# Graph convolution with layer norm: GpSimd's two operations per graph taken over by ScalarE, the residual in four wide operations, and a new order of the work

### What is the reference?

```python
# x (8, 2048, 64), adj W (8, 2048, 2048), U (2048, 16), float32
Ws = 0.5 * (W + swapaxes(W, -1, -2))
A = sigmoid(U @ U.T)
K = Ws * A[None, :, :]
deg = maximum(K.sum(axis=-1), 1e-12)
d = rsqrt(deg)
K = K * d[:, :, None] * d[:, None, :]
y = w_scale * einsum('bnm,bmc->bnc', K, x)
z = x + y
out = (z - mean(z)) / sqrt(var(z) + 1e-5)      # over the 64 channels
```

### What does the change do?

GpSimd's two operations per graph are gone. In their place ScalarE gets, per graph but the last, 16 operations that sum z (`means`), and 16 that apply scale and shift (`normalise`); the squares take the mean as their bias. The residual is two multiplies and two adds of 512 columns. The multiply by A is one operation per row of tiles (16 a graph, not 24). The orders change as well: TensorE finishes a graph's products and turned result before it begins the next graph's chunks; the loads of W run up to four pieces ahead of those of the transpose in the queue; the small steps of a scale chain stand together and at other pieces; each root on ScalarE stands right behind the last turned chunk of its block's diagonal; at the start U comes in four loads, and 8 of the 40 pieces of A are made after the first chunks.

```diff
+    ORDER = [("chunk", 0, 9), ("turn", 0, 2), ("chunk", 0, 2), ("turn", 0, 2), ("chunk", 0, 2), ("turn", 0, 2),
+             ("chunk", 0, 2), ("turn", 0, 2), ("chunk", 1, 7), ("turn", 1, 2), ("chunk", 1, 2), ("turn", 1, 2),
+             ("chunk", 1, 2), ("chunk", 2, 3), ("turn", 1, 2), ("chunk", 2, 2), ("turn", 1, 1),
+             ("chunk", 2, 2), ("chunk", 3, 3), ("turn", 1, 1), ("turn", 2, 8), ("turn", 3, 6), ("y", 0, 1), ("turn", 3, 2), ("y", 1, 1)]
+    left = [list(chunks) for chunks in CHUNKS]
+    CHUNK_ORDER = [(I, *left[I].pop(0)) for kind, I, n in ORDER if kind == "chunk" for _ in range(n)]
...
+    LAST_CHUNK = [max(n for n, k in enumerate(CHUNK_ORDER) if k[0] == I) for I in range(S)]
+    MEANS_AFTER = {LAST_CHUNK[1]: range(0, S // 2), NCH - 1: range(S // 2, S)}
+    SQUARES_AFTER = {NCH - 1: range(S)}
+    LEAD = 4
+    SCALE_AT = {0: (0, 9), 1: (0, 18), 2: (1, 0), 3: (1, 2)}
+    RESIDUAL_AT = 12
...
+    EARLY = 32
+    LATE = (3, 4)
...
+            def load_w(g):
+                b, t = g // NP, PIECES[g % NP][0]
+                if b:
+                    sp.wait_ge(product_done, turn_at(b - 1, t // S, t % S, 1) + 1)
+                    if t < S:
+                        sp.wait_ge(kt_ready, LAST_CHUNK[t // S] + (b - 1) * NCH + 1)
+                sp.dma_start(row_piece(g % NP), packed(adj, g)).then_inc(piece_in[g % NP], 16)
+            ahead = 0
+            for g in range(B * NP):
+                while ahead < B * NP and ahead <= g + min(LEAD, g // S):
+                    load_w(ahead)
+                    ahead += 1
+                if RING_FREE[g]:
+                    sp.wait_ge(sum_done, RING_FREE[g])
+                sp.dma_start(ring_piece(g), packed(adj_t, g)).then_inc(piece_in[g % NP], 16)
...
-                pe.wait_ge(k_up, b * NP + BLOCK_PIECES[I])
+                pe.wait_ge(k_up, b * NT + (I + 1) * S)
...
-                pe.wait_ge(k_low, chunk_at(b, I, I, S - 1) + 1)
-                if 2 * m < I:
-                    pe.wait_ge(k_low, chunk_at(b, min(I - 1, 2 * m + 1), I, S - 1) + 1)
+                pe.wait_ge(k_low, b * NCH + ROWS_TURNED[I] + 1)
...
             for b in range(B):
-                for I in range(S):
-                    stage(b, I)
...
+                chunks = list(CHUNK_ORDER)
+                turns = [list(TURNS[I]) for I in range(S)]
+                for kind, I, n in ORDER:
+                    for _ in range(n):
+                        if kind == "chunk":
+                            turn_tiles(b, *chunks.pop(0))
+                            if b == 0 and NCH - 1 - len(chunks) in LATE:
+                                for k in late_outer(NCH - 1 - len(chunks)):
+                                    outer(k)
+                        elif kind == "turn":
+                            product(b, I, *turns[I].pop(0))
+                        else:
+                            transpose_y(b, I)
...
+            def times_a(b, t):
+                dve.wait_ge(sum_done, b * NP + LAST_PIECE[t] + 1)
                 if b == 0:
-                    dve.wait_ge(a_ready, A_READY[p])
-                nc.vector.scalar_tensor_tensor(row_piece(p), row_piece(p), 1.0, a_piece(p), ALU.mult, ALU.mult,
-                                               accum_out=part[:, t, k:k + 1]).then_inc(k_up, 1)
+                    dve.wait_ge(a_ready, A_READY[t])
+                nc.vector.scalar_tensor_tensor(row(t), row(t), 1.0, a_row(t), ALU.mult, ALU.mult,
+                                               accum_out=part[:, t, 0:1]).then_inc(k_up, 1)
 
             def rsqrt_step(k, square, root_in, to, cols, done, step, at):
...
             def residual(b):
                 dve.wait_ge(y_ready, 2 * (b + 1))
                 dve.wait_ge(dw_ready, b + 1)
-                for t in range(NT):
-                    last = residual_tile(b, t)
+                for m in range(2):
+                    y, cols = y_half(m), halves[m]
+                    nc.vector.tensor_tensor(y, y, dw[:, cols].rearrange("p (h q) -> p h q", h=2).unsqueeze(3)
+                                            .to_broadcast([P, 2, S, C]), ALU.mult).then_inc(y_scaled, 1)
+                for m in range(2):
+                    y, z = y_half(m), xz[:, b % 3, halves[m], :].rearrange("p (h q) c -> p h q c", h=2)
+                    dve.wait_ge(y_scaled, 2 * b + m + 1)
+                    last = nc.vector.tensor_tensor(z, y, z, ALU.add)
                 last.then_inc(z_ready, 1)
-                dve.wait_ge(z_ready, b + 1)
-                nc.vector.tensor_scalar(nmean[:, :], zsum[:, :], -1.0 / C, None, ALU.mult).then_inc(nmean_ready, 1)
 
...
+                    else:
+                        dve.wait_ge(rstd_ready, b + 1)
+                        nc.vector.tensor_tensor(shift[:, :], nmean[:, :], rstd[:, :], ALU.mult).then_inc(shift_ready, 1)
 
...
-                    if 0 <= k < 7 and b - back >= 0:
-                        scale_step(b - back, I, k)
+                for I, (back, at) in SCALE_AT.items():
+                    if p == at and b >= back:
+                        for k in (range(2, 7) if half else range(2)):
+                            scale_step(b - back, I, k)
                 if b and half and p == RESIDUAL_AT:
                     residual(b - 1)
-                k = 2 * (p - NORM_AT) + half
-                if b >= 2 and 0 <= k < 5:
-                    deviation_step(b - 2, k)
+                if b >= 2 and p == NORM_AT:
+                    for k in (range(1, 6) if half else range(1)):
+                        deviation_step(b - 2, k)
 
...
                 sum_piece(b, 0)
                 for p in range(NP):
-                    extra(b, p, 0)
                     if p + 1 < NP:
                         sum_piece(b, p + 1)
-                    times_a(b, p)
+                    extra(b, p, 0)
+                    if p in LAST_PIECE:
+                        times_a(b, PIECES[p][0])
                     extra(b, p, 1)
...
+            def means(b, part_of):
+                act.wait_ge(z_ready, b + 1)
+                for t in range(part_of * S, (part_of + 1) * S):
+                    last = nc.scalar.activation(psY[:, t * C:(t + 1) * C], xz[:, b % 3, t, :], ACT.Identity,
+                                                scale=-1.0 / C, accum_out=nmean[:, t:t + 1])
+                if part_of == S - 1:
+                    last.then_inc(nmean_ready, 1)
             def squares(b, part_of):
-                act.wait_ge(centred, b + 1)
+                act.wait_ge(nmean_ready, b + 1)
                 for t in range(part_of * S, (part_of + 1) * S):
                     last = nc.scalar.activation(psY[:, t * C:(t + 1) * C], xz[:, b % 3, t, :], ACT.Square,
-                                                accum_out=zsq[:, t:t + 1])
+                                                bias=nmean[:, t:t + 1], accum_out=zsq[:, t:t + 1])
                 if part_of == S - 1:
                     last.then_inc(zsq_ready, 1)
+            def normalise(b, part_of):
+                act.wait_ge(shift_ready, b + 1)
+                for t in range(part_of * S, (part_of + 1) * S):
+                    last = nc.scalar.activation(xz[:, b % 3, t, :], xz[:, b % 3, t, :], ACT.Identity,
+                                                bias=shift[:, t:t + 1], scale=rstd[:, t:t + 1])
+                if part_of == S - 1:
+                    last.then_inc(norm_done, 1)
 
             def root_of_var(b):
                 act.wait_ge(var_ready, b + 1)
...
-                    if n == 7:
-                        root_of_deg(b, 0)
+                if b:
+                    drain_y(b - 1, 0)
+                if b >= 2:
+                    for k in range(S // 2):
+                        normalise(b - 2, k)
                 if b:
                     drain_y(b - 1, 1)
-                for n, (J, c) in enumerate(CHUNKS[1]):
-                    mirror(b, 1, J, c)
-                    if n == 0 and b >= 2:
+                for n, (I, J, c) in enumerate(CHUNK_ORDER):
+                    mirror(b, I, J, c)
+                    if b == 0 and n in LATE:
+                        for k in late_outer(n):
+                            sigmoid(k)
+                    if (I, J, c) == (I, I, S - 1) and (b or I):
+                        root_of_deg(b, I)
+                    elif b == 0 and n == LATE[-1]:
+                        root_of_deg(0, 0)
+                    if b >= 2 and n == LAST_CHUNK[0]:
+                        for k in range(S // 2, S):
+                            normalise(b - 2, k)
                         store(b - 2)
-                    if n == 8:
-                        root_of_deg(b, 1)
-                for n, (J, c) in enumerate(CHUNKS[2]):
-                    mirror(b, 2, J, c)
-                root_of_deg(b, 2)
-                for n, (J, c) in enumerate(CHUNKS[3]):
-                    mirror(b, 3, J, c)
-                if b:
-                    squares(b - 1, 0)
-                root_of_deg(b, 3)
```

(97 more changed lines are left out.)

17 lines of the change are left out of this document (4 added, 13 removed).

### Where does the old version spend its time?

One profiled execution on the slowest core, in us unless ns is written; L12 is line 12 of the kernel. 1 busy time (PEld: TensorE's weight loads), 2 busy tenths in 40 slices (PEclk: granted clock), 3 DMA queues, 4 the chain that ended last, 5 costly groups with the idle time before them and its releaser, 6 DMA issues.

```text
span 498.8 us, 7452 instructions
## 1 busy us (share of the span) xinstructions
PE 416.4 (83%) x2128; PEld 200.5 (40%) x2128; DVE 418.7 (84%) x1136; ACT 225.8 (45%) x931; POOL 34.7 (7%) x20
## 2 busy tenths in 40 slices
PE   2996978997899689987899688997899688997950
PEld 1664432543245333543245332543245332543320
DVE  0798879898999979997999979997899979993225
ACT  2677431553446343552446342652536343652532
POOL 0000000010010101010010101010010101010100
PEclk9999998998899899997899898997899998997995
DMA  7999989988899799897999799997999799860011
GB/s 279 405 388 390 340 296 389 386 309 314 302 380 320 292 373 387 309 338 276 341 383 310 299 368 380 332 346 263 353 382 316 291 370 398 312 226 1 0 43 43
DMA packets 58071, 152.54 MB, mean 306 GB/s; under 512 B 6576, under 2 KB 12720, under 8 KB 57904
## 3 DMA queue, kind: packets, MB, share of 16 engines
q1 hardware_dynamic: 55728, 143.16, 78.0%
q10 hardware_dynamic: 2304, 8.91, 4.5%
HBM read 147.85 MB, written 4.19 MB: 305 GB/s over the span
## 4 chain that ended last, share of the span: by engine, by line
DVE 46%; PE 31%; issue 9%; DMA 8%; ACT 5%; DVEq 0%
DVE K L296 18%; PE acc L249 17%; DVE K L303 16%; PE psM L233 8%; DMA L<-in_adj_t_dram 6%; DVE xz L348 5%; ACT low L438 4%; PE acc L224 3%; PE psY L224 2%; DMA low<-in_u_t_dram 2%; DVE xs L340 2%; ACT psY L468 1%; DVE nwt L312 1%; DVE inv L309 1%; PE psY L259 1%
## 5 line engine op out<-in xcount | busy, mean ns | idle before, releaser
L249 PE MATMUL acc<-K,xs 128*64 128x512 f32 x640 | 193.3, 619 | 3.5 <-issue 2.0
L303 DVE SCALAR_TENSOR_TENSOR K<-K,A 128x1024 f32<-128x1024 f32 (+4 forms) x192 | 195.7, 1022 | 0.0
L296 DVE TENSOR_TENSOR K<-K,L 128x1024 f32<-128x1024 f32 (+4 forms) x192 | 173.8, 908 | 15.8 <-DMA L<-in_adj_t_dram 15.4
L249 PE MATMUL acc<-low,xs 128*64 128x512 f32 x384 | 143.3, 697 | 43.9 <-DVE xs L340 43.9
L438 ACT ACTIVATE low<-psM 128x512 f32<-128x512 f32 x192 | 112.2, 596 | 96.6 <-PE psM L233 96.6
L233 PEld LDWEIGHTS psM<-ident,K 128*128 128x128 f32 x960 | 108.3, 145 | 76.2 <-issue 45.5
L233 PE MATMUL psM<-ident,K 128*128 128x128 f32 x960 | 129.4, 285 | 7.9 <-DVE K L303 6.4
L249 PEld LDWEIGHTS acc<-low,xs 128*64 128x64 f32 x384 | 35.9, 155 | 116.1 <-issue 63.4
L438 ACT ACTIVATE K<-psM 128x128 f32<-128x128 f32 (+2 forms) x96 | 36.1, 383 | 97.1 <-PE psM L233 96.4
L249 PEld LDWEIGHTS acc<-K,xs 128*64 128x64 f32 x640 | 49.7, 140 | 62.5 <-issue 59.1
L438 ACT ACTIVATION_READ_ACCUMULATOR low<-psM 128x1 f32 x192 | 39.1, 204 | 0.0
(11 more groups left out here) (37 smaller groups left out, 145.3 us busy)
## 6 DMA issues: line engine op xcount, KB each, us to landing
K<-in_adj_dram SPq DMA_DIRECT2D x40, 448.0 KB, 6.2
L<-in_adj_t_dram SPq DMA_DIRECT2D x40, 448.0 KB, 5.6
K<-in_adj_dram SPq DMA_DIRECT2D x32, 512.0 KB, 5.9
L<-in_adj_t_dram SPq DMA_DIRECT2D x32, 512.0 KB, 4.6
K<-in_adj_dram SPq DMA_DIRECT2D x40, 384.0 KB, 5.1
L<-in_adj_t_dram SPq DMA_DIRECT2D x40, 384.0 KB, 5.6
K<-in_adj_dram SPq DMA_DIRECT2D x40, 320.0 KB, 5.7
L<-in_adj_t_dram SPq DMA_DIRECT2D x40, 320.0 KB, 5.9
```

The source lines that it names most:

```text
L249: last = nc.tensor.matmul(acc[h * C:(h + 1) * C, m * SQ:(m + 1) * SQ], xs[:, I * S + r, :], moving(I, 2 * m + h, r), start=(I == 0 and r = ...
L296: nc.vector.tensor_tensor(row_piece(p), row_piece(p), ring_piece(b * NP + p), ALU.add).then_inc(sum_done, 1)
L303: nc.vector.scalar_tensor_tensor(row_piece(p), row_piece(p), 1.0, a_piece(p), ALU.mult, ALU.mult, accum_out=part[:, t, k:k + 1]).then_inc( ...
```

### How fast was the old version?

| | before |
|---|---|
| median of 3 runs | 495.61 us (494.9 to 497.82) |
| profiled execution, own time | 501.52 us |
| profiled execution, span | 498.8 us |
| TensorE matmul busy | 416.4 us, 83% |
| VectorE busy | 418.7 us, 84% |
| ScalarE busy | 225.8 us, 45% |
| GpSimd busy | 34.7 us, 7% |
| HBM read and written | 147.85 and 4.19 MB |
| ScalarE square of a tile of 128x64 | 212 ns, and 191 ns to read its sum |
| GpSimd multiply by the deviation | 2380 ns, 7 times |

### Did it help?

Slower: a run takes 2.9% more time than it did.

The changed kernel took 511.41 us (median of 4 runs, 510.37 to 513.19) beside 496.72 us for the kernel before on the same chip: a ratio of 1.029, with a 95% interval of 1.023 to 1.036. It is slower, where 459 us was forecast.

The account below looks back on a forecast made before the run. It took VectorE as leading, with TensorE and DMA close behind: 5.5 us less a graph, 38 us in seven graphs, and 3 at the start take 495.6 to about 455; 4 for stalls gives 459 us, range 443 to 480.

Parts of the forecast that it names:

- VectorE leads ... what the change removes lies on VectorE's path: Steady part: VectorE, busy 52.9 of about 57 us a graph, sets the time; removing 7.4 us of its path gains 5.5.
- DMA ... that is 51 us: Loads in the steady part: 19 MB a graph at 371 GB/s take 51 us, so not all the gain arrives.
- Two stretches ... 4.8 us a graph: Chain stretches without a releaser, 2.57 and 2.25 us, read as VectorE held up while GpSimd works: 4.8 us a graph.
- the two terms together: Per graph on VectorE: the 4.8 us of hold-up by GpSimd and the 1.1 us saved on the residual.
- The residual ... 1.1 us: Residual on VectorE: 3.29 us should become 2.2 with four wide operations, saving 1.1 us a graph.
- perhaps 1 us a graph: VectorE's waits for roots: part goes as TensorE and ScalarE reach the chunks sooner, perhaps 1 us a graph.
- 1 to 2 us of new wait: VectorE asks for the variance at piece 6 behind ScalarE's queued sums: about 1 to 2 us of new wait.
- ScalarE's new work ... some 10 us a graph ... so it fits: ScalarE, 25 us busy a graph, gets some 10 us of new work, which was said to fit.
- The end of 54 us stays: Stretch after the steady part: its 54 us were taken as unchanged.
- The divided load of U and the eight postponed pieces of A bring about 3 us: Start of the kernel: U in divided loads and eight pieces of A made later save about 3 us.
- engines waiting for each other in the new order: Graph's end: VectorE and TensorE wait for each other 7 us a graph, giving 502 us; slower by over 1% had 0.05.

### Why was the prediction wrong?

The kernel took 511.4 us, where 459 us was forecast and the kernel before took 496.7.

**What decided the outcome.** The new order of the work. With GpSimd's operations and the tile-by-tile residual put back and the new order kept, the kernel took 517.6 us, 4.1% more than the kernel before; the replacement of GpSimd's operations then brought it down to 511.4. Over the whole run VectorE did 23.8 us less work and stood idle for 36.4 us more: 34.2 us more for the ring's loads, 14.0 more for row sums, 16.6 less for roots. By stretches, from one execution of each kernel, the first graph took 10.5 us more, the seven that follow 3.2 more and the end 2.7 more, while the first sum came 3.8 earlier. The replacement isn't free in itself either: made alone in the order of before, with ScalarE's operations at places of my choice, it cost 12.1 us (509.5 us): the scale and shift stood before the drain of the product, and VectorE waited 31.9 us for the turned result.

**"VectorE leads ... what the change removes lies on VectorE's path": the step that failed.** The prediction took VectorE as the engine that sets the time, subtracted the work taken from it, 7.4 us a graph together with shorter waits for roots, and let 5.5 of them arrive. VectorE's busy time between two starts of graphs did fall, from 52.0 to 48.7 us, and the waits for roots fell by 1.9 us a graph; yet the graph took 57.0 us where it had taken 56.2. In the seven graphs VectorE's waits for loads rose from 6.6 to 35.9 us and those for row sums from nothing to 10.0. The prediction had taken the waits over from the old order, but the change rewrote the order of all queues.

Two waits of similar length now stand at the passage from one graph to the next, and each hides the other. With the loads of W up to four pieces ahead, the last small pieces of the transpose and the first pieces of the next graph come late: 32.6 of the 35.9 us. Without the lead that falls to about 11 us, and VectorE waits instead for block 2's row sums, 26.3 us in place of 1.6. It asks for them at piece 0 of the next graph, while TensorE and ScalarE need 12.6 us from the scaled inputs of block 1 to deliver them. The time hardly moved (510.0 us). Only when, in addition, the two scale chains were moved back by one piece did it fall, to 499.2 us. So the two places together are worth 12.2 us; how much the later chains bring with the lead kept isn't shown.

**"DMA ... that is 51 us": a bound read as the next limit, which was not it.** The prediction let DMA's bytes set a floor of 51 us a graph. (147.85 MB in eight graphs are 18.5 MB and not 19 each, so by its own rate of 371 GB/s the floor is 50.) DMA was fully busy at the passage between graphs (share 1.05, at 416 GB/s, from 175 to 180 us, where a graph ends), and that is where VectorE waited for loads; over a whole graph it was not the limit. With a quarter of the bytes left out the changed kernel still took 504.0 us; 30.4 us of waits for loads went, and 20.6 us of waits for row sums came. With the loads of W not run ahead it took 510.0 us: waits for loads 21.8 us down, for row sums 23.7 up. The larger number in the list of waits was no cause by itself; each time another wait took its place. Why the waits for loads grow again when VectorE asks later (27.8 to 38.4 us) isn't shown: during its wait of 4.7 us for row sums the loads went on at 367 to 371 GB/s, and they nearly stopped (52 GB/s) only some 2 us after it.

**"Two stretches ... 4.8 us a graph": right in kind, too large.** The prediction read two stretches of the chain without a releaser, 2.57 and 2.25 us, as VectorE held up by GpSimd. GpSimd does hold VectorE. In the kernel before, the multiply by A of 896 columns took 2.79 us beside GpSimd's operation (VectorE and GpSimd in the timelines of the kernel before):

```profile
161.98 2.79 DVE L303 SCALAR_TENSOR_TENSOR K<-K,A 128x896 f32<-128x896 f32 x1
```
```profile
161.35 2.48 POOL L540 TENSOR_TENSOR xz<-xz,nmean 128x1024 f32<-128x1024 f32 x1 [16.94 <-DVE nmean L358]
```

The 33 others of 896 columns took 1.08 to 1.09 us. All 13 multiplies that ran beside a GpSimd operation were lengthened like this, two in a graph. The hold was 1.7 us, 3.4 us a graph; the prediction took the chain's unexplained stretch of 2.57 us whole, though it held the multiply's own time. The Trainium skill, in SBUF — State Buffer, Who interferes with whom, says that a VectorE instruction with two SBUF inputs contends with a GpSimd instruction that reads SBUF. By that rule, the trace agrees: both inputs of the multiply lie in SBUF. In the new order the whole replacement was worth 10.5 us in seven graphs, 1.5 us each, not the 5.9 us of the two terms together.

**"The residual ... 1.1 us" and "perhaps 1 us a graph" for roots: about right.** The four wide operations of the residual took 2.40 us (L381 and L386 in the chain of waits) against 3.29, so 0.9 us.

VectorE's waits for roots fell in the seven graphs from 17.4 to 3.8 us, 1.9 a graph. The "1 to 2 us of new wait" for the variance didn't come in them; it came once, at the end, with 5.7 us.

**"ScalarE's new work ... some 10 us a graph ... so it fits": the size about right, the conclusion wrong.** ScalarE's busy time per graph rose from 25.4 to 36.6 us, and room in its total didn't help: with nearly all of the new sums and of the scale and shift left out the kernel took 499.6 us, 11.8 less. In the profiled execution the seven graphs were 7.8 us shorter, where this work stands before turned tiles and the drain of the product, and the end 4.9 us.

**"The end of 54 us stays": missed.** The prediction left the stretch after the steady part as it was. The last but one graph's 16 scale-and-shift operations (5.32 us) stand between the drain of the last product and the last graph's squares. The chain of the changed kernel at its end:

```profile
488.82 0.59 ACT yT L479
489.40 5.32 ACT xz L505 x16
...
495.14 2.77 ACT psY L518 x16
```

From the last sum on, the end grew from 46.6 to 49.3 us; with GpSimd's operations put back in the new order it was 43.3.

**"The divided load of U and the eight postponed pieces of A bring about 3 us": half of it turned around.** The first sum came 3.8 us earlier. But the root of the first block stood behind the postponed pieces in ScalarE's order, and VectorE waited 6.2 us for it. With all pieces made first, and the first root no longer behind them, the kernel took 506.7 us, 4.7 less, and the first sum came as early. The first graph took 58.7 us against 48.2; with the loads of W not ahead it took 54.5, and with all pieces first 55.3. So the lead and the postponed pieces, some 4 and 3 us, are most of its loss.

The prediction did name the way it came out, engines waiting for each other in the new order, with a price of 7 us a graph. It gave it a chance of 5%; its working checks whether each engine's new work fits into its idle time, and only for the variance when a result is asked for. The waits did come, but beside the work that was saved they made a graph only 0.5 us longer; the rest of the loss lay in the first graph and at the end.

**What stays open.** The single effects (10.8 us for the places of the chains, 11.8 for ScalarE's work, 4.7 for the pieces of A) were measured one at a time and on two variants; they overlap to an unknown degree, and no run joins them all in a kernel that computes everything. TensorE's new order and the wider multiplies by A were never taken back by themselves. What the replacement of GpSimd is worth in the order of before with well placed operations on ScalarE isn't shown either; the one run of it placed them badly.

### What carries over to other kernels?

When a change rewrites the order of the queues, the sum of removed busy time isn't a forecast: for each result that crosses engines, compare when it is asked for in the new order with how long the path to it is. If two waits of similar length stand at the same place of a loop, removing one shows nothing; look whether the other grew by as much, and then remove both. Work moved to an engine at half load can still be dear if it stands in program order before something that another engine waits for; here it cost 4.9 us in one place at the end, and 1.1 us a graph before.

### What did the runs show of the hardware?

An operation of 128x64 on ScalarE became dearer with each operand taken per partition. From the page of the changed kernel (mean ns in the second number after the bar):

```profile
L505 ACT ACTIVATE xz<-xz,shift,rstd 128x64 f32<-128x64 f32 x112 | 38.5, 429 | 3.9 <-DVE shift L401 3.9
...
L497 ACT ACTIVATE psY<-xz,nmean 128x64 f32<-128x64 f32 x112 | 33.4, 298 | 0.2
...
L489 ACT ACTIVATE psY<-xz 128x64 f32<-128x64 f32 x112 | 23.7, 212 | 0.0
```

With none it took 212 ns (so did the squares of the kernel before, without their bias), with a bias 298, with a bias and a scale 429 (this one also writes to SBUF and not to PSUM). The Trainium skill, in ScalarE: Activation LUTs, What ACT_TABLE_LOAD costs, gives about 93 ns for each such operand. For the bias the trace agrees (86 ns); the step to the third is 131 ns, with two things changed at once.

TensorE ran slowly just where it was waited for. The windows of the changed kernel round a passage between graphs (clock in the third number from the end):

```profile
170.00:175.00 5.00, 2.14 (x6) 0.76 (x8) 4.07 (x13) 2.52 (x9) 0.00 (x0) 0.68 0.96 370
175.00:180.00 5.00, 5.00 (x20) 2.15 (x16) 2.92 (x11) 1.38 (x4) 0.00 (x0) 0.63 1.05 416
180.00:185.00 5.00, 4.89 (x31) 2.78 (x30) 2.45 (x2) 3.95 (x25) 0.00 (x0) 1.00 0.79 307
```

It had stood idle for 3.6 us for block 1's inputs, and the granted clock was then the lower of its two levels, 1.2 in place of 2.4 GHz (0.50 from 172.8 to 176.5 us). In the chain, eight entries of the product took 3.68 us here and 1.99 us soon after, at the full clock. So here TensorE's wait lengthened the path behind it by 1.7 us.
